# Two attentions on one core: the product of values taken for two steps in one run at every second step

### Which function is being tuned?

```python
# first attention: sh is the group-normalised image, (1024, 128)
qh, kh, vh = split_heads(sh @ wq.T), split_heads(enc @ wk.T), split_heads(enc @ wv.T)   # (8, 1024, 16)
scores = jnp.einsum('bhqd,bhkd->bhqk', qh, kh) / math.sqrt(hd)
standard_out = jnp.einsum('bhqk,bhkd->bhqd', jax.nn.softmax(scores, axis=-1), vh)
...
# second attention, on layer-normalised tokens, then a mixture of experts
q, k, v = jnp.split(x @ w_qkv, 3, axis=-1)
dots = jnp.einsum('bhqd,bhkd->bhqk', heads(q), heads(k)) * SCALE
out = jnp.einsum('bhqk,bhkd->bhqd', jax.nn.softmax(dots, axis=-1), heads(v))
```

### What was edited?

At an odd step neither attention multiplies values; at an even step n (from 2 on) it multiplies those of n - 2 and n - 1, one behind the other, between the third and the fourth maximum block. The two places where the last step's values are multiplied now take those of the last two. The products themselves, their number, their inputs and their order among each other are as before, and so are the three `prob` buffers and the other engines' programs.

```diff
--- before.py
+++ after.py
@@ -888,7 +888,8 @@
                     scores(a, n, 1)
                 for f, j in blocks[2:3]:
                     max_block(f, j)
-                if run and n:
+                if run and n and n % 2 == 0:
+                    weigh_values(a, n - 2)
                     weigh_values(a, n - 1)
                 for f, j in blocks[3:]:
                     max_block(f, j)
@@ -920,6 +921,7 @@
                                            start=False, stop=True)
                         mm.then_inc(ms_ready, 1)
                     if n == 0:
+                        weigh_values(0, 2 * STEPS - 2)
                         weigh_values(0, 2 * STEPS - 1)
                     else:
                         q, t = (n - 1) // NT, (n - 1) % NT
@@ -1006,6 +1008,7 @@
                     for name in small.token.get(n, ()):
                         small_product(name)
                 if token:
+                    weigh_values(1, 2 * STEPS - 2)
                     weigh_values(1, 2 * STEPS - 1)
 
 
```

### What did one profiled run look like?

How to read it: one execution, slowest core, us unless ns; L and a number is a source line. 1 busy time by engine, 2 the same in 40 slices (tenths; PEclk the granted TensorE clock), 3 DMA queues, 4 the chain that set the end, 5 groups by cost and what they waited for, 6 DMA issues and landing times. The chain is left out here.

```text
span 3525.3 us, 43672 instructions
## 1 busy us (share of the span) xinstructions
PE 2893.1 (82%) x15502; PEld 1195.4 (34%) x15502; DVE 2249.0 (64%) x4177; ACT 1705.5 (48%) x2519; POOL 635.0 (18%) x558
## 2 busy tenths in 40 slices
PE   4789788988889798897889888897979978897955
PEld 1225222262224432262223522253322622235225
DVE  4764867466673777557674766647775576847750
ACT  1355354545555365554555455553645545454523
POOL 3010322013010220103220230102201041202222
PEclk9899799998999799997999899997989979998967
DMA  4014320072103530153211711134301631026314
GB/s 99 1 49 155 63 53 31 19 194 51 26 31 98 129 61 3 49 170 63 38 32 46 181 40 24 37 119 102 61 19 33 178 67 26 32 62 165 60 50 154
DMA packets 171618, 252.93 MB, mean 72 GB/s; under 512 B 26323, under 2 KB 80287, under 8 KB 171215
## 3 DMA queue, kind: packets, MB, share of 16 engines
q1 hardware_dynamic: 162127, 230.65, 26.2%
q0 software_dynamic: 9216, 18.89, 2.1%
HBM read 192.59 MB, written 56.86 MB: 71 GB/s over the span
## 5 line engine op out<-in xcount | busy, mean ns | idle before, releaser
L1278 DVE TENSOR_REDUCE blockmax<-ps 128x1 f32<-128x512 f32 x1656 | 1088.4, 685 | 469.6 <-PE ps L685 458.7
L1105 ACT ACTIVATE prob<-ps 128x1024 f32<-128x1024 f32 x1024 | 997.6, 1021 | 685.5 <-PE ps L861 676.1
L685 PE MATMUL ps<-ks,qs 96*128 96x512 bf16 x1656 | 669.8, 418 | 290.2 <-DVE blockmax L1278 186.5
L861 PE MATMUL ps<-qs,ks 99*128 99x512 bf16 x2048 | 636.1, 400 | 14.0 <-DMA qs<-maxrow_dram 11.0
L685 PEld LDWEIGHTS ps<-ks,qs 96*128 96x128 bf16 x1656 | 161.9, 102 | 983.1 <-DVE blockmax L1278 754.7
L1149 ACT ACTIVATE prob<-ps,b1t 128x128 f32<-128x128 f32 x828 | 236.4, 369 | 182.7 <-PE ps L960 182.7
L578 POOL TENSOR_TENSOR rs<-vn,vec 128x1 f32<-128x1 f32 (+1 forms) x43 | 42.9, 997 | 1521.2 <-DVE vn L1227 1021.7
L861 PEld LDWEIGHTS ps<-qs,ks 99*128 99x128 bf16 x2048 | 199.1, 103 | 281.8 <-issue 88.4
L875 PE MATMUL ps<-prob,va_b 128*32 128x512 f32 x2048 | 289.3, 638 | 0.0
L875 PE MATMUL ps<-prob,va_a 128*32 128x512 f32 x2048 | 285.0, 630 | 0.0
L1289 DVE TENSOR_REDUCE blockmax<-ps 128x2 f32<-128x1024 f32 x224 | 260.6, 1217 | 9.5 <-PE ps L721 6.5
(11 more groups left out here) (225 smaller groups left out, 3346.7 us busy)
## 6 DMA issues: line engine op xcount, KB each, us to landing
shared<-in_w SPq DMA_DIRECT2D x108, 256.0 KB, 3.3
prob<-in_w SPq DMA_DIRECT2D x108, 256.0 KB, 3.8
parts_dram<-parts SPq DMA_DIRECT2D x34, 768.0 KB, 5.5
ks<-parts_dram SPq DMA_DIRECT2D x204, 128.0 KB, 4.6
qs<-parts_dram SPq DMA_DIRECT2D x204, 128.0 KB, 7.1
routed<-in_w SPq DMA_DIRECT2D x90, 256.0 KB, 3.7
xe<-in_w SPq DMA_DIRECT2D x54, 256.0 KB, 3.2
oatt<-in_w SPq DMA_DIRECT2D x54, 256.0 KB, 3.6
```

Of the source, the lines that this page charges most:

```text
L685: pe.matmul(ps[:, MX + n % 2, :], qs[0:ROWS, slot, h, tile * P:(tile + 1) * P], ks[0:ROWS, slot, h, cols(k)], start=True, stop=True).then_ ...
L861: mm = pe.matmul(ps[:, SC + h, :], ks[:, slot_of(a, g), h, t * P:(t + 1) * P], qs[:, slot_of(a, g), h, cols(q)], start=True, stop=True)
L1105: act.activation(prob[:, n % 3, 2 * pr:2 * pr + 2, :], ps[:, SC + 2 * pr:SC + 2 * pr + 2, :], ACT.Exp, scale=HD ** -0.5).then_inc(exp_done ...
L1278: dve.tensor_reduce(blockmax[:, unit_of(j), cell_of(j), k:k + 1], ps[:, MX + n % 2, :], AX.X, ALU.max).then_inc(blocks_used[f], 1)
```

### How fast was the old version?

| | |
|---|---|
| median of 3 runs | 3528.21 us (3521.02 to 3531.83) |
| profiled execution: its own time, its span | 3527.05 us, 3525.3 us |
| TensorE busy | 2893.1 us (82%) |
| VectorE busy | 2249.0 us (64%) |
| ScalarE busy | 1705.5 us (48%) |
| GpSimd busy | 635.0 us (18%) |
| granted clock of TensorE, mean | 0.918 |
| products of values, busy | 289.3 and 285.0 us |
| products of maximum blocks, busy; idle before them | 669.8 us; 290.2 us |
| products of scores, busy; idle before them | 636.1 us; 14.0 us |

### What did the forecast say?

TensorE's order and VectorE's reductions were taken to share the bound inside an attention. Pairs of steps summed to 8.3 us longer per image, 66 us in eight; two thirds, 44 us, gave 3572 us, between 3520 and 3625.

### Did it help?

New time over old: 1.035, so slower.

| | before | changed |
|---|---|---|
| median | 3527.3 us (3521.02 to 3536.46, 8 runs) | 3650.49 us (3642.8 to 3661.1, 8 runs) |
| span of the profiled execution | 3525.3 us | 3652.8 us |
| granted clock of TensorE, mean | 0.918 | 0.903 |

The ratio is 1.035, with a 95% interval of 1.0331 to 1.037: 123 us slower.

A forecast was written before the change was run, and what follows sets the result against it.

The forecast's parts named there:

- The price of uneven steps: Both attentions, even and odd steps: VectorE idles longer behind the run; 66 us in eight images, of which 44 us taken.
- A run of about 1.9 us in place of two of 1.00 us: Value products on TensorE: joining two steps' runs saves 0.15 us for each of 256 pairs, 38 us where TensorE binds.
- VectorE idles about 1.1 us in an even step: Even steps: only two banks hold blocks, at most 1.37 us of reductions, so VectorE idles 1.1 us instead of 0.3.
- A pair without small products 0.6 us longer: Even and odd step together, neither with a small product on TensorE: 0.6 us longer, about 8 pairs per image, +4.8 us.
- One with two, 0.15 us shorter: Pair of steps with two small products on TensorE: 0.15 us shorter, about 11 pairs per image, -1.7 us.
- the walk: Walking the order through by kinds of step pairs: 8.3 us longer per image, 66 us in eight images.
- One with a single small product 0.4: Pair of steps with one small product on TensorE: 0.4 us longer, about 10 pairs per image, +4.0 us.
- A pair without blocks 0.4 us longer: Pair of steps without maximum blocks: ScalarE waits for the next scores behind the run; about 3 pairs per image, +1.2 us.
- I take two thirds, 44 us: Whole sum: 66 us in eight images cut to 44 us, since VectorE's own work often hides such gaps.
- The three buffers add no wait: The three buffers: no added wait, as the values of n - 3 stand ahead of the scores of n in TensorE's order.
- The strongest way to the other side: VectorE catches up at the small products and the 38 us saved stay, giving 3490 us; faster was given 0.17.

### Why was the prediction right or wrong?

The direction was right, the size was not: 3572 us forecast, with 3625 us as the upper end, and 3650.49 us measured. Two steps failed. The price of uneven steps, put at 44 us, was 80 to 85 us, and the loss to TensorE's clock, which was no term of the sum, was 41 to 47 us.

The main cause is the one that was named, at nearly twice its price. The change takes the products of values of a step, which hold TensorE 1.00 us, out of each odd step and makes them in the even step behind it. An even step gets 0.86 us longer by it (the run for two steps holds TensorE 1.86 us). The odd step gives back 1.00 us only where TensorE alone was its limit. Elsewhere VectorE, with its reductions (four of 0.685 us in most steps) and its other work, sets the odd step, and it gives back 0.1 to 0.8 us or nothing: step 9 of the token attention stays 3.94 us long and step 21 of the first attention 3.83 us, at full clock, with 1.0 us less for TensorE to do. With products added at three odd steps, which kept the clock from falling behind them, the first attention took 132.2 us per image against 125.7 before the change: 6.4 us. With 3.35 us in the token attention and 0.86 us between the two this is 10.6 us, 85 us in eight images. It is an upper bound, as the low clock still held 157 us of that first attention against 126 before. With products added at eleven odd steps it held 127 us, and the first attention took 132.3 us, some 0.9 us of which were the added products themselves; by that kernel the uneven steps come to about 80 us.

The second cause was not in the forecast. Behind three odd steps of the first attention (9, 19 and 21), in which TensorE now waits 1.6 to 1.75 us in one piece for VectorE (0.6 to 1.0 us before), its clock is halved, and then the run of two is what the low clock slows: 3.64 us in place of 1.92 in step 10. The time at the low clock in this attention went from 126 to 257 us in eight images. With four products of the same size added back at each of the three odd steps, about 1.0 us of work 24 times, 100 us of that and 41 us of this attention's time were gone, although the kernel did more work. This is what shows the clock as a cause. (That 85 and 41 us make up 126 of the 127 us between the profiled executions of the two kernels is no second proof: both are read against the same attention of 132.2 us. By the kernel with eleven added, the clock's part is 47 us.) The Trainium skill describes such a case in "TensorE: Matmul & The Clock Gate", section "A second HAM failure mode: psum-queue depth-cycling": an engine that goes idle briefly between groups of products, as it cycles through PSUM's banks, has its clock swing between the two levels. This trace agrees, with a wait of 1.75 us for a bank in step 9, at whose end the clock falls.

Point by point:

- "A run of about 1.9 us in place of two of 1.00 us, 0.15 us saved for each pair": right, 1.92 us and 0.14 us.
- "VectorE idles about 1.1 us in an even step, where it idled 0.3 us": the mechanism right, both figures low; 1.48 us and 0.63 us, and the 0.63 us stood in the quoted row of the kernel before.
- "A pair without small products 0.6 us longer": 0.50 us in steps 26 and 27 of the token attention (5.98 to 6.48 us). "One with two, 0.15 us shorter": right for steps 12 and 13 of the token attention (7.63 to 7.52 us), wrong for 8 and 9 (7.64 to 8.49 us), where step 9 gives nothing back. In the mean of the seven such pairs that can be read at full clock (two of them in the kernel with products added at three steps) it was 0.36 us longer, the term of the walk that was furthest off: 0.5 us on each of 11 pairs and eight images is some 45 us (an estimate). "One with a single small product 0.4": some 0.12 us longer in the mean of nine, so that this term was too dear by some 20 us. "A pair without blocks 0.4 us longer, as ScalarE waits behind the run": 0.87 us in steps 28 and 29 of the first attention (4.22 to 5.09 us), twice as much.
- "I take two thirds, 44 us, since VectorE's own work often hides such gaps": the step that failed in the sum. In the sum nothing was hidden; VectorE's own work is what holds the odd steps long, and the full 66 us of the walk were already less than the 80 to 85 us of the runs.
- The granted clock was no term at all, and no reason was given for leaving it out. The stretch of the first attention that the forecast quoted had it at 0.89 and TensorE idle 6 us of 30, so that a change that leaves it idle longer in half the steps had a price in clock to be worked out: at least 41 us, shown in this attention alone.
- "The three buffers add no wait": right. 740 of the 748 us that ScalarE idled ahead of its exponentials ended with the scores.
- The strongest way to the other side, that VectorE catches up at the small products and 38 us are gained, did not come about: no image of either attention got shorter between its first and its last step than the mean of before.

Two ways to mend the unevenness left the whole kernel where it was (3653 and 3648 us). In a pair of steps without small products they changed little: 5.98 us before and 6.48 us changed, 6.48 us with five blocks in even steps and three in odd ones, since only two blocks can be open while TensorE is at the values, and 6.42 us with the two steps' products a block apart, both in the even step. In other pairs five blocks and three did mend it, as in steps 8 and 9 of the token attention (7.64 us before, 8.49 changed, 7.77 so), and the first attention got 4.4 us per image shorter; a longer wait for the transfer of the row maxima and a clock that was low for longer took as much back in the token attention. What stays open is the clock in the token attention. The same program of it had 26.2 us per image at the low clock in one kernel and 33 to 35 us in two others, 3.4 to 4.9 us longer per image, and the two attentions changed alone cost 108 and 64 us where both together cost 123. Kernels with the same program in a stretch differ in the steps in which the clock falls; no run here tells what decides it.

### What carries over to other kernels?

Work that stands in a wait costs nothing where it is, and nearly its whole length where it is moved to, if that step has no wait to spare (0.86 of 1.00 us here); before moving or batching an instruction, read for each step whose wait it fills. A saving of 0.14 us in the start of a run is soon lost when the steps become uneven and only two banks lie between producer and consumer. And where TensorE already runs at a mean clock under 1.0, a wait that grows has two prices: itself, and the slower products behind it.

### What was not expected of the hardware?

- In the first attention a wait of 1.75 us within a step in which TensorE was busy 2.69 of 4.65 us came just ahead of a step with the clock at 0.53 on average, which took 6.74 us (3.18 us before the change); with four products of 1.0 us together put into that wait the clock stayed at 1.00 and the step behind it took 3.94 us.
- The fall repeats in step 10 of all eight images (5.3 to 6.8 us), while in the token attention the same steps fall in one kernel and not in another: step 30 took 3.70 us in the changed kernel and 5.44 us (mean of eight images) with the token attention changed alone.
- Eight float32 products of 32 columns in a row (sixteen entries of the profile) take 1.92 us against 1.07 for four: an entry lasts 0.63 us, so that they overlap, and only 0.14 us is saved by joining two runs.
